# Attention stage of a two-layer kernel: GpSimd's pair sums and rows of ones cut per head, and the ones products moved ahead of the second cross product

## The chip, the cores and the metric

The program runs on one core of a Trainium2 chip. The metric is the device time of one execution in microseconds (us). The engines are PE (TensorE), DVE (VectorE), ACT (ScalarE) and POOL (GpSimd); SP is the queue that issues most DMAs.

## The reference

There are four stages, each reading the output of the one before, for 8 batches of 512 tokens of width 256: a cross attention with 16 heads, a feed-forward layer with ternary weights, a cross attention with 8 heads, and a feed-forward layer with GELU. The change touches the third alone:

```python
Q = split_heads(layernorm(x), 8) * 32 ** -0.5       # 512 queries, heads of depth 32
K, V = split_heads(memory[..., :256]), split_heads(memory[..., 256:])   # 1024 keys
logits = Q @ K.T + b + -1e30 * (1 - mask)
x = x + softmax(logits) @ V
```

## The kernel before, in words

The third stage is the function `cross_attention_8`. The eight heads of a batch form two groups of four (`GH = 4`), so there are N = 16 groups G. For a group the 1024 keys are walked in 8 key tiles (`kt`) of 128. Two kinds of scores are computed. First come the plain scores S (L1565), 16 per group, queries on the partitions: DVE takes their row maxima (`maximum`, L1803). Then the maxima are split into a high and a low part (`split_maxima`, L1815 and L1817), turned by PE (unit M) and copied by ACT as two more rows of the queries `qT`. Then come the cross scores X (L1610), keys on the partitions, two heads at a time, so two X units per key tile; the maxima go in with the contraction, for which the keys `kT` have two rows of ones (`kT[..][SPLIT:DEEP]`, L1518 and L1523). ACT takes the exponent (L1699) into `pT`, a ring of 4 key tiles.

`weighted_values` (L1623) multiplies `pT` of a key tile with V; it waits for both exponents of its tile. The denominators are the sums of `pT` over the keys. POOL adds the tiles pairwise (`add_pair`, L1514: one instruction over all four heads, 128 x 2048), and PE multiplies each sum with ones (`totals`, L1633), four times per group. Once per group `turn_back` (unit T) turns values and denominators, and DVE divides and adds the residual (`output`, L1823 to L1833). Four column blocks of 32 of the array hold the four heads in L1623 and L1633.

The order is written out by hand. The plain scores, the maxima and the turns of group G+1 or G+2 are interleaved into the key tiles of G by the table `FILL`; the ones products stand at the places of `TOTALS = {4: 0, 6: 1, 8: 2, 10: 3}`, that is at key tiles 4 and 6 and at tiles 0 and 2 of the next group. Units X, S, M, K (turn of keys), Q (turn of queries) and T share three PSUM slots in rotation: a unit may start when the unit three places before it has been read out. In key tile kt, PE's order is: first X, first FILL unit, `weighted_values` of kt-1, second X, second FILL unit, `totals` if due, third FILL unit.

```python
FILL = [
    [("S", 1, 0), ("S", 1, 1), ("S", 1, 2)],
    [("Q", 2, 0), ("S", 1, 3), ("S", 1, 4)],
    [("K", 2, 0), ("S", 1, 5), ("S", 1, 6)],
    [("S", 1, 7), ("S", 1, 8), ("S", 1, 9)],
    [("T", -1, 0), ("S", 1, 10)],
    [("M", 1, 0), ("S", 1, 11), ("S", 1, 12)],
    [("S", 1, 13), ("S", 1, 14)],
    [("S", 1, 15), ("M", 1, 1)],
]
```

On DVE, `split_maxima` of the first half stands at the start of kt 4, ahead of `output`; the second half stands at the end of kt 7, followed in even groups by `make_penalty` of the next batch (L1769 to L1776, an instruction each on the penalty row and on the small column `pen_key`). In odd groups kt 1 ends with `statistics` and kt 6 with `normalise_x` (L1762) of a later batch. At the stage's start DVE normalises the first batch while POOL writes the rows of ones: `kT[0]` before the root that the norm needs, `kT[1]` and `kT[2]` right after it. SP then packs keys: 8 DMAs of the high part (L1457), a wait for the low part, and 4 DMAs (L1461).

Of the kernel before, what the change touches and what calls it, by code (L numbers as in the profile page):

```python
# [15 lines left out]
F32 = mybir.dt.float32  # L16
# [19 lines left out]
def identity(nc, pool, ident, sem):  # L36

    nc.gpsimd.memset(ident[:, :], 0.0).then_inc(sem, 1)
    pool.wait_ge(sem, 1)
    nc.gpsimd.affine_select(out=ident[:, :], in_=ident[:, :], compare_op=ALU.not_equal, fill=1.0,  # L40
                            base=0, pattern=[[-1, P]], channel_multiplier=1).then_inc(sem, 1)
# [1257 lines left out]
def cross_attention_8(nc, batches, x2, ctx, mask, b_logit, x3):  # L1299
    HEADS, DH = 8, 32  # L1300
    GH = 4
    GROUPS = HEADS // GH
    GD = GH * DH
    SPLIT = 3 * DH
    DEEP = SPLIT + 2
    N = batches * GROUPS
    BIG = 3e38
    RING = 4
# [19 lines left out]
    def fill(G, kt):  # L1328
        return [(kind, G + ahead, n) for kind, ahead, n in FILL[kt] if 0 <= G + ahead < N]

    def tile(G, kt):
        return G * MT + kt
# [9 lines left out]
    def wait(eng, semaphore, value):  # L1342

        if value > 0:
            eng.wait_ge(semaphore, value)

    def totals_at(G, kt):

        for shift, of in ((kt, G), (kt + MT, G - 1)):
            if shift in TOTALS and 0 <= of < N:  # L1350
                return of, TOTALS[shift]
        return None

    with ExitStack() as es:
        def sb(name, shape, dt=F32):
            return es.enter_context(nc.sbuf_tensor("c_" + name, shape, dt))

        def sem(name):
            return es.enter_context(nc.semaphore("c_" + name))
# [13 lines left out]
        kT = [sb(f"kT{i}", [P, GH, M], F32R) for i in range(3)]  # L1373
# [4 lines left out]
        pT = [sb(f"pT{i}", [P, GH, S]) for i in range(RING)]  # L1378
        ps = [sb(f"ps{i}", [P, GH, S]) for i in range(2)]
# [7 lines left out]
        const_done, ones_done, b_loaded, x_loaded, mask_loaded = sem("const_done"), sem("ones_done"), sem("b_loaded"), sem("x_loaded"), sem("mask_loaded")  # L1387
# [4 lines left out]
        chain, stats_done, rstd_done, xn_done = sem("chain"), sem("stats_done"), sem("rstd_done"), sem("xn_done")  # L1392
        mask_chain, penalty_done = sem("mask_chain"), sem("penalty_done")
        m_high, m_ready, m_rows = sem("m_high"), sem("m_ready"), sem("m_rows")
        pv_step, ps_done, sums_done, copied = sem("pv_step"), sem("ps_done"), sem("sums_done"), sem("copied")
# [96 lines left out]
        @block.gpsimd  # L1492
        def _(pool):
            identity(nc, pool, ident, const_done)
            nc.gpsimd.memset(half[:, :, :], -0.5).then_inc(const_done, 1)
            nc.gpsimd.memset(ones[:, :], 1.0).then_inc(const_done, 1)
            for i in range(2):
                nc.gpsimd.memset(ml[i][:, :, :].bitcast(F32), 0.0).then_inc(const_done, 1)
            pool.wait_ge(const_done, 6)
            nc.gpsimd.tensor_scalar(identr[:, :], ident[:, :], 1.0, 0.0, ALU.mult, ALU.add).then_inc(const_done, 1)  # L1500

            def root(b):

                pool.wait_ge(stats_done, b + 1)
                nc.gpsimd.tensor_tensor(rstd[:, :, 0:1], mv[:, :, 1:2], half[:, :, :], ALU.pow).then_inc(rstd_done, 1)

            def add_pair(G, j):
                c = tile(G, 2 * j + 1)
                for kt in (2 * j, 2 * j + 1):
                    for pair in range(2):  # L1510
                        i, n = place["X", G, kt * 2 + pair]
                        pool.wait_ge(slot_free[i], n + 1)
                wait(pool, sums_done, G * PAIRS + j - 1)
                nc.gpsimd.tensor_tensor(ps[j % 2][:, :, :], pT[(c - 1) % RING][:, :, :], pT[c % RING][:, :, :], ALU.add  # L1514
                                        ).then_inc(ps_done, 1)

            pool.wait_ge(const_done, 7)
            nc.gpsimd.memset(kT[0][SPLIT:DEEP, :, :].bitcast(F32), 1.0).then_inc(ones_done, 1)  # L1518
            pool.wait_ge(ones_done, 1)
            root(0)  # L1520
            pool.wait_ge(rstd_done, 1)
            for i in (1, 2):
                nc.gpsimd.memset(kT[i][SPLIT:DEEP, :, :].bitcast(F32), 1.0).then_inc(ones_done, 1)  # L1523
            pool.wait_ge(ones_done, 3)
            root(1)
            for G in range(N):
                for j in range(PAIRS):
                    add_pair(G, j)
                    if j == 0 and G % 2 and (G + 3) // 2 < batches:
                        root((G + 3) // 2)  # L1530
# [3 lines left out]
        def _(pe):  # L1534
# [52 lines left out]
            def shared(unit):  # L1587
                kind, X, n = unit
                if kind == "S":
                    scores(X, n)  # L1590
                elif kind == "M":
                    turn_maxima(X, n)
                elif kind == "K":
                    turn_keys(X)
                elif kind == "Q":
                    turn_queries(X)
                else:
                    turn_back(X)

            def cross(G, kt, pair):  # L1600

                if kt == 0 and G < 3:
                    pe.wait_ge(ones_done, G + 1)
                if kt == 0:
                    i, turned = place["M", G, pair]
                    pe.wait_ge(slot_free[i], turned + 1)
                out, full = acquire(("X", G, kt * 2 + pair))
                for h in range(2):
                    e = 2 * pair + h
                    mm = nc.tensor.matmul(out[:, h * S:(h + 1) * S], kT[G % 3][0:DEEP, e, kt * P:(kt + 1) * P],  # L1610
                                          qT[G % 3][0:DEEP, e, :], start=True, stop=True)
                mm.then_inc(full, 1)

            def weighted_values(G, kt):

                for pair in range(2):
                    i, n = place["X", G, kt * 2 + pair]
                    pe.wait_ge(slot_free[i], n + 1)
                if kt == 0:
                    pe.wait_ge(v_loaded[G % 2], (G // 2) * 16 + 16)  # L1620
                    wait(pe, copied, G * 2 - 1)
                for e in range(GH):
                    mm = nc.tensor.matmul(pv[e * DH:(e + 1) * DH, :], v[G % 2][:, kt, e * DH:(e + 1) * DH],  # L1623
                                          pT[tile(G, kt) % RING][:, e, :], start=(kt == 0), stop=(kt == MT - 1))
                mm.then_inc(pv_step, 1)

            def totals(G, j):

                pe.wait_ge(ps_done, G * PAIRS + j + 1)
                if j == 0:  # L1630
                    wait(pe, copied, G * 2)
                for e in range(GH):
                    mm = nc.tensor.matmul(sm[e * DH:(e + 1) * DH, :], ones[:, :], ps[j % 2][:, e, :],  # L1633
                                          start=(j == 0), stop=(j == PAIRS - 1))
                mm.then_inc(sums_done, 1)

            pe.wait_ge(const_done, 7)
            for G in range(FIRST, N + 1):
                for kt in range(MT):
                    todo = fill(G, kt)  # L1640
                    if 0 <= G < N:
                        cross(G, kt, 0)
                    if todo:
                        shared(todo[0])
                    if kt and 0 <= G < N:
                        weighted_values(G, kt - 1)
                    if not kt and 0 <= G - 1:
                        weighted_values(G - 1, MT - 1)
                    if 0 <= G < N:
                        cross(G, kt, 1)  # L1650
                    for unit in todo[1:2]:
                        shared(unit)
                    if totals_at(G, kt):
                        totals(*totals_at(G, kt))
                    for unit in todo[2:]:
                        shared(unit)

# [476 lines left out]
```

## Time and profile before

| | |
|---|---|
| median of 3 runs | 4016.7 us (4004.76 to 4023.65) |
| profiled execution, time | 4023.55 us |
| its span, first to last instruction | 4021.7 us |
| PE busy over the span | 3540.1 us (88%) |
| DVE busy | 2639.2 us (66%) |
| ACT busy | 1794.5 us (45%) |
| POOL busy | 1254.6 us (31%) |
| third stage | from 3089.4 to about 3775.5 us of the span |

The shares are averages over four stages with different limits; the third stage has to be read in its own window. A busy share of PE is not PE at its peak, since matmuls are pipelined. In a timeline, the bracket behind a row is the idle time of the engine just before it, and what ended it.

### The profile page before, as it was taken

How to read it: one execution, taken by the hardware profiler on the slowest of the kernel's cores; microseconds unless marked ns; L12 is line 12 of the kernel's file. 1: busy time of each engine (PE TensorE's matmuls, PEld its weight loads, DVE VectorE, ACT ScalarE, POOL GpSimd, SP SyncE). 2: the span in 40 equal slices, each digit the busy share in tenths (PEclk: the TensorE clock that was granted, in tenths of full speed). 3: DMA queues.
4: the chain of work that ended last, by engine and by line, in shares of the span. 5: the costliest groups of instructions: out<-in, count | busy, mean ns of one | idle time of the engine just before them, and what ended most of it. 6: DMA issues, size and time to landing. Idle time of an engine off the chain costs nothing. (4 is left out here: it accounts for less than half of the span.)

```text
span 4021.7 us, 62869 instructions
## 1 busy us (share of the span) xinstructions
PE 3540.1 (88%) x21858; PEld 2578.9 (64%) x21874; DVE 2639.2 (66%) x4956; ACT 1794.5 (45%) x2730; POOL 1254.6 (31%) x878
## 2 busy tenths in 40 slices
PE   7999999999999999999999999998454898889688
PEld 6777777777777777777777777776232344334377
DVE  5765767566566756657666665674787777787444
ACT  3444445344444534444443444443343455555322
POOL 3322322323242232323223232321001244444422
PEclk9999999999999999999999999999697799999899
DMA  2000001000100100100010010000212534442111
GB/s 77 23 29 30 18 29 35 15 23 29 35 18 29 35 15 23 38 26 18 29 35 24 14 43 25 14 24 4 71 58 77 133 101 125 108 118 74 44 43 32
DMA packets 200163, 174.80 MB, mean 43 GB/s; under 512 B 21600, under 2 KB 177632, under 8 KB 199904
## 3 DMA queue, kind: packets, MB, share of 16 engines
q1 hardware_dynamic: 199328, 170.64, 14.8%
q8 instruction: 152, 2.49, 0.3%
q10 hardware_dynamic: 576, 0.79, 0.1%
q14 instruction: 107, 0.88, 0.1%
HBM read 116.86 MB, written 16.78 MB: 33 GB/s over the span
## 5 line engine op out<-in xcount | busy, mean ns | idle before, releaser
L716 DVE CUSTOM_DVE_ANT_0 a_scored<-a_slot,a_zero 128x1024 f32<-128x1024 f32 x512 | 626.4, 1223 | 672.9 <-PE a_slot L486 653.2
L637 ACT ACTIVATE a_probs<-a_scored,a_bias 128x1024 f32<-128x1024 f32 x512 | 591.2, 1155 | 488.3 <-DVE a_bias L720 487.7
L497 PE MATMUL a_tb<-a_ident,a_probs 128*128 128x128 f32 x4096 | 559.4, 279 | 88.8 <-DVE a_pt L726 76.7
L497 PEld LDWEIGHTS a_tb<-a_ident,a_probs 128*128 128x128 f32 x4096 | 488.7, 144 | 181.6 <-DVE a_pt L726 88.0
L513 PE MATMUL a_pv<-a_pt,a_v 128*64 128x256 f32 x4096 | 531.2, 397 | 2.7 <-issue 2.7
L340 POOL TENSOR_SCALAR a_kst<-a_k_raw 128x1024 fp32r<-128x1024 f32 x128 | 132.3, 1051 | 1243.4 <-ACT a_k_raw L619 1243.4
L1699 ACT ACTIVATE c_pT<-c_slot,c_pen_key 128x1024 f32<-128x1024 f32 x256 | 284.8, 1114 | 255.5 <-PE c_slot L1610 254.7
L1514 POOL TENSOR_TENSOR c_ps<-c_pT 128x2048 f32<-128x2048 f32 x64 | 294.1, 4596 | 334.5 <-ACT c_pT L1699 265.5
L643 ACT COPY a_pt<-a_tb 128x512 f32<-128x512 f32 x512 | 298.4, 583 | 221.2 <-PE a_tb L497 219.7
L1803 DVE CUSTOM_DVE_ANT_0 c_plain<-c_slot,c_penalty 128x1024 f32<-128x1024 f32 x256 | 305.8, 1221 | 120.8 <-PE c_slot L1565 100.3
L513 PEld LDWEIGHTS a_pv<-a_pt,a_v 128*64 128x64 f32 x4096 | 274.5, 140 | 162.5 <-issue 66.6
L726 DVE COPY a_pt<-a_tb 128x512 f32<-128x512 f32 x512 | 348.6, 681 | 40.4 <-PE a_tb L497 40.4
L413 PE MATMUL a_slot<-a_wvh,a_cTh 128*128 128x256 f32 x1024 | 295.3, 288 | 16.6 <-ACT a_q_raw L630 16.6
L414 PE MATMUL a_slot<-a_wvl,a_cTh 128*128 128x256 f32 x1024 | 289.6, 283 | 0.0
L415 PE MATMUL a_slot<-a_wvh,a_cTl 128*128 128x256 f32 x1024 | 289.4, 283 | 0.0
L742 DVE TENSOR_TENSOR a_kst<-a_k_raw,a_kst 64x1024 fp32r<-64x1024 f32 x128 | 253.0, 1977 | 4.0
L486 PE MATMUL a_slot<-a_kst,a_qs0h 128*128 128x512 f32 x512 | 222.5, 435 | 17.4 <-issue 16.0
L486 PE MATMUL a_slot<-a_kst,a_qs1h 128*128 128x512 f32 x512 | 221.9, 433 | 10.3 <-ACT a_q_raw L630 9.4
L413 PEld LDWEIGHTS a_slot<-a_wvh,a_cTh 128*128 128x128 f32 x1024 | 195.8, 191 | 35.7 <-issue 35.7
L413 PE MATMUL a_slot<-a_cTh,a_wkh 128*128 128x512 f32 x512 | 214.0, 418 | 1.9 <-issue 1.9
L486 PE MATMUL a_slot<-a_kst,a_qs0l 128*128 128x512 f32 x512 | 210.4, 411 | 0.0
L1610 PE MATMUL c_slot<-c_qT,c_kT 98*128 98x512 f32 x512 | 186.5, 447 | 25.8 <-DVE c_o L1826 13.4
(234 smaller groups left out, 6854.2 us busy)
## 6 DMA issues: line engine op xcount, KB each, us to landing
a_ctx_in<-in_ctx SPq DMA_DIRECT2D x32, 512.0 KB, 4.6
a_wk_raw<-in_L_xattn_Wkv SPq DMA_DIRECT2D x64, 256.0 KB, 2.8
a_wv_raw<-in_L_xattn_Wkv SPq DMA_DIRECT2D x32, 512.0 KB, 3.9
c_kT<-c_kh SPq DMA_DIRECT2D x128, 128.0 KB, 2.4
a_wq_raw<-in_L_xattn_Wq SPq DMA_DIRECT2D x64, 128.0 KB, 2.5
c_k_in<-in_ctx SPq DMA_DIRECT2D x16, 512.0 KB, 4.2
c_kT<-c_kl SPq DMA_DIRECT2D x64, 128.0 KB, 2.4
c_v<-in_ctx SPq DMA_DIRECT2D x16, 512.0 KB, 3.9
```

What stands on the lines that cost most here:

```text
L413: nc.tensor.matmul(out, a[0], b[0], start=start, stop=False)
L414: nc.tensor.matmul(out, a[0], b[1], start=False, stop=False)
L415: return nc.tensor.matmul(out, a[1], b[0], start=False, stop=stop)
L486: mm = nc.tensor.matmul(out[:, n * 512:(n + 1) * 512], qs[par][w][:, e, t * P:(t + 1) * P], kst[par][e][:, n * 512:(n + 1) * 512], start=( ...
L497: mm = nc.tensor.transpose(tb[k][:, j * P:(j + 1) * P], p[s % 2][:, m:m + P], ident[:, :])
L513: mm = nc.tensor.matmul(pv[h][e * DH:(e + 1) * DH, 0:HALF], v[:, k, col:col + DH], pt[h][:, e, k, :], start=(k == 0), stop=(k == MT - 1))
L637: nc.scalar.activation(p[s % 2][:, :], scored[s % 2][:, :], ACT.Exp, bias=bias[:, s:s + 1], scale=SCALE, accum_out=dsum[:, s:s + 1]).then_ ...
L643: nc.scalar.copy(pt[h][:, e, 0:4, t * P:(t + 1) * P], tb[0][:, :].rearrange("p (k q) -> p k q", k=4)).then_inc(tb_free[0], 1)
L716: nc.vector.tensor_tensor_reduce(scored[s % 2][:, :], src[:, :], zero[:, 0:1].to_broadcast([P, M]), 1.0, LEAST, ALU.add, ALU.max, rowmax[: ...
L726: nc.vector.tensor_copy(pt[h][:, e, 4:8, t * P:(t + 1) * P], tb[1][:, :].rearrange("p (k q) -> p k q", k=4)).then_inc(tb_free[1], 1)
L1514: nc.gpsimd.tensor_tensor(ps[j % 2][:, :, :], pT[(c - 1) % RING][:, :, :], pT[c % RING][:, :, :], ALU.add).then_inc(ps_done, 1)
L1803: nc.vector.tensor_tensor_reduce(plain[s % 2][:, :], src[:, :], penalty[:, :], 1.0, -BIG, ALU.add, ALU.max, top[X % 2][:, e, t:t + 1]).the ...
```

## The change

`add_pair` issues one addition per head (four of 128 x 512) in place of one of 128 x 2048, and signals after the last. The rows of ones of all three `kT` buffers are written after the first norm is done (`xn_done`), again one instruction per head: twelve of 2 x 1024 in place of three of 2 x 4096. On PE, `totals` moves from behind the second FILL unit to directly behind `weighted_values`, ahead of the second X.

```diff
-                nc.gpsimd.tensor_tensor(ps[j % 2][:, :, :], pT[(c - 1) % RING][:, :, :], pT[c % RING][:, :, :], ALU.add
-                                        ).then_inc(ps_done, 1)
+                for e in range(GH):
+                    ins = nc.gpsimd.tensor_tensor(ps[j % 2][:, e, :], pT[(c - 1) % RING][:, e, :], pT[c % RING][:, e, :],
+                                                  ALU.add)
+                ins.then_inc(ps_done, 1)
 
             pool.wait_ge(const_done, 7)
-            nc.gpsimd.memset(kT[0][SPLIT:DEEP, :, :].bitcast(F32), 1.0).then_inc(ones_done, 1)
-            pool.wait_ge(ones_done, 1)
             root(0)
-            pool.wait_ge(rstd_done, 1)
-            for i in (1, 2):
-                nc.gpsimd.memset(kT[i][SPLIT:DEEP, :, :].bitcast(F32), 1.0).then_inc(ones_done, 1)
+            pool.wait_ge(xn_done, 1)
+            for i in range(3):
+                for e in range(GH):
+                    ins = nc.gpsimd.memset(kT[i][SPLIT:DEEP, e, :].bitcast(F32), 1.0)
+                ins.then_inc(ones_done, 1)
             pool.wait_ge(ones_done, 3)
             root(1)
```

```diff
                     if not kt and 0 <= G - 1:
                         weighted_values(G - 1, MT - 1)
+                    if totals_at(G, kt):
+                        totals(*totals_at(G, kt))
                     if 0 <= G < N:
                         cross(G, kt, 1)
                     for unit in todo[1:2]:
                         shared(unit)
-                    if totals_at(G, kt):
-                        totals(*totals_at(G, kt))
                     for unit in todo[2:]:
                         shared(unit)
```

## Rows read from the trace of the kernel before

**Rows 1.** Busy time by stretch: span, then busy us of each engine, clock, DMA.
```profile
3302.00:3341.00 39.00, 36.53 (x206) 16.32 (x204) 28.89 (x50) 24.04 (x26) 20.80 (x5) 1.00 0.44 114
...
3353.20:3356.80 3.60, 3.60 (x16) 1.53 (x16) 1.73 (x3) 1.59 (x2) 0.00 (x0) 0.56 0.22 25
```

**Rows 2.** Timeline of PE, second turn of maxima (kt 7) of four groups: start, length.
```profile
3187.75 0.54 PE L1574 MATMUL c_slot<-c_identr,c_ml 128*128 128x128 f32 x4 [0.22 <-DVE c_ml L1817]
...
3308.42 0.54 PE L1574 MATMUL c_slot<-c_identr,c_ml 128*128 128x128 f32 x4 [0.59 <-DVE c_ml L1817]
...
3344.68 0.53 PE L1574 MATMUL c_slot<-c_identr,c_ml 128*128 128x128 f32 x4 [0.28 <-DVE c_ml L1817]
...
3734.41 0.53 PE L1574 MATMUL c_slot<-c_identr,c_ml 128*128 128x128 f32 x4 [0.28 <-DVE c_ml L1817]
```

**Rows 3.** Timeline of PE, from kt 3 to kt 5 of one group.
```profile
3325.02 0.74 PE L1610 MATMUL c_slot<-c_qT,c_kT 98*128 98x512 f32 x2
...
3326.97 0.73 PE L1610 MATMUL c_slot<-c_qT,c_kT 98*128 98x512 f32 x2 [0.28 <-ACT c_pT L1699]
...
3328.79 1.06 PE L1623 MATMUL c_pv<-c_pT,c_v 128*32 128x512 f32 x8
3329.78 0.73 PE L1610 MATMUL c_slot<-c_qT,c_kT 98*128 98x512 f32 x2
...
3330.90 1.06 PE L1633 MATMUL c_sm<-c_ps,c_ones 128*32 128x512 f32 x8
3332.93 0.73 PE L1610 MATMUL c_slot<-c_qT,c_kT 98*128 98x512 f32 x2 [0.96 <-DVE c_o L1826]
```

**Rows 4.** Timeline of ACT, the exponent of the X unit at 3325.02.
```profile
3325.80 1.11 ACT L1699 ACTIVATE c_pT<-c_slot,c_pen_key 128x1024 f32<-128x1024 f32 x1 [0.94 <-PE c_slot L1610]
```

**Rows 5.** Groups of instructions by shape, 3148 to 3762: busy us, mean ns, idle before.
```profile
L1815 DVE TENSOR_SCALAR c_ml<-c_top 128x8 fp32r<-128x8 f32 x30 | 48.6, 1621 | 1.3
L1776 DVE TENSOR_SCALAR c_pen_key<-c_pen_key,c_b_col 128x8 f32<-128x8 f32 x7 | 31.7, 4531 | 0.0
```

**Rows 6.** Timelines of DVE and POOL in the same groups.
```profile
3305.37 1.38 DVE L1762 TENSOR_SCALAR c_xn<-c_x_in,c_mv,c_rstd 128x256 f32<-128x256 f32 x4
...
3328.71 3.07 DVE L1815 TENSOR_SCALAR c_ml<-c_top 128x8 fp32r<-128x8 f32 x1
...
3346.01 4.53 DVE L1776 TENSOR_SCALAR c_pen_key<-c_pen_key,c_b_col 128x8 f32<-128x8 f32 x1
...
3327.17 4.57 POOL L1514 TENSOR_TENSOR c_ps<-c_pT 128x2048 f32<-128x2048 f32 x1 [4.85 <-ACT c_pT L1699]
...
3345.82 4.69 POOL L1514 TENSOR_TENSOR c_ps<-c_pT 128x2048 f32<-128x2048 f32 x1 [3.73 <-ACT c_pT L1699]
```

**Rows 7.** Timeline of PE, kt 0 and kt 2 of the group after.
```profile
3352.00 0.72 PE L1565 MATMUL c_slot<-c_kT,c_qT 96*128 96x512 f32 x2 [2.31 <-DVE c_top L1803]
...
3364.14 0.74 PE L1565 MATMUL c_slot<-c_kT,c_qT 96*128 96x512 f32 x2 [0.99 <-DVE c_kl L1784]
```

**Rows 8.** Timelines of POOL, DVE, SP's queue and PE at the stage's start.
```profile
3090.00 0.12 POOL L1496 MEMSET c_ones<- 128x32 f32 x1
...
3097.38 7.11 POOL L1523 MEMSET c_kT<- 2x4096 f32 x2
...
3097.36 7.92 DVE L1762 TENSOR_SCALAR c_xn<-c_x_in,c_mv,c_rstd 128x256 f32<-128x256 f32 x4 [1.22 <-POOL c_rstd L1505]
...
3100.96 3.68 DVE L1762 TENSOR_SCALAR c_xn<-c_x_in,c_mv,c_rstd 128x256 f32<-128x256 f32 x1
...
3109.29 6.06 SPq L1457 DMA_DIRECT2D c_kT<-c_kh  x8
...
3121.04 2.93 PE L1565 MATMUL c_slot<-c_kT,c_qT 96*128 96x512 f32 x6 [12.83 <-DMA c_kT<-c_kl]
```

**Rows 9.** Timeline of PE, the last group and its end.
```profile
3742.28 1.07 PE L1623 MATMUL c_pv<-c_pT,c_v 128*32 128x512 f32 x8 [0.83 <-ACT c_pT L1699]
...
3767.40 1.07 PE L1633 MATMUL c_sm<-c_ps,c_ones 128*32 128x512 f32 x8 [2.77 <-POOL c_ps L1514]
```

## The prediction, made before the kernel was built

> **What bounds the kernel now.** I read the page first, and from it only where the third stage lies. Its shares do not help: this stage is a sixth of the span. Then I asked for the busy time by stretch inside the stage: over 39 us of steady work PE is busy 36.53, DVE 28.89, ACT 24.04 and POOL 20.80, at full clock [rows 1]. So PE sets the pace and the time can only change through PE's idle time, its clock, or its order. Next came PE's timeline, for the period and the holes. The second turn of the maxima is a good mark: from group 0 (3187.75) to group 14 (3734.41) seven pairs of groups take 546.66 us, 78.09 us per pair [rows 2]. The two groups of a pair differ: the even one takes 36.26 us (3308.42 to 3344.68), so the odd one takes 41.8 us [rows 2]. The holes say why. In each group PE waits 0.96 us for DVE's `c_o` [rows 3]. After each even group it waits 2.31 us for a maximum and then runs at a lowered clock for some us: the stretch of 3.60 us has a granted clock of 0.56, that is mostly 1.2 GHz in place of 2.4 [rows 1, 7]. Two tiles later it waits 0.99 us for the low keys [rows 7]. Before the turn of the maxima it waits 0.59 us in the odd group and 0.28 us in the even [rows 2].
>
> The groups of instructions of DVE name the cause. L1815 writes 8 elements per partition and takes 1621 ns on average, 48.6 us in 30 of them; L1776 is as small and takes 4531 ns, 31.7 us in 7 [rows 5]. Beside POOL's timeline it is plain: L1815 starts at 3328.71 and lasts to 3331.78, POOL's sum of 4.57 us started at 3327.17 and ends at 3331.74; L1776 starts at 3346.01 and lasts to 3350.54, POOL's sum ends at 3350.51 [rows 6]. DVE stands still until POOL's instruction is over. The stage's start shows the same: four norm instructions take 7.92 us beside two memsets of 7.11 us together, and 1.38 us where no POOL instruction is in the way [rows 6, 8].
>
> Does DVE get its turn between two POOL instructions that follow each other? The four norms are the test. The first started at 3097.36, and the second starts at 3100.96, when the first memset (3.5 us) was over and the next one was already due [rows 8]. So yes: one VectorE instruction per gap. On this the whole forecast rests.
>
> **Part 1: rows of ones behind the norm.** The norm takes 1.38 us in place of 7.92 [rows 6, 8]: it ends 6.5 us earlier. What follows is a chain to the first plain scores: turns on PE, ACT's copies, SP's 8 DMAs (6.06 us), 4 more, and their landing at 3121.04 [rows 8]. Every link moves with the norm if its other inputs are there; the view of the DMA issues has the first keys and the mask landed ahead of the norm's new end, 3097.36 + 1.38 = 3098.7. What is new beside that chain: twelve memsets of about 7.11 / 8 = 0.89 us, plus a fixed part of at most 0.12 us (a memset of 32 elements takes that) [rows 8], 11 to 12 us of POOL from 3098.7 on. DVE must get its four penalty instructions, and then the low queries and keys, past them. Each of the four may wait one memset, so up to 4 x 1.0 us; the low keys are wanted only when SP's 8 DMAs have been issued, 6.06 us after the high keys [rows 8]. That cover is enough: 6.5 us gained, with 6.5 - 4 = 2.5 as the lower end if the cover fails. POOL's next job, the second root, comes long after.
>
> **Part 2: sums per head.** A sum of 4.57 us becomes four of about 1.14 us plus a fixed part. The trace has no small addition on POOL; the bounds are 0 and 0.12 us (the small memset) [rows 8], and I take 0.1, so 1.22 us each, 4.9 us in all. POOL has the time (20.80 of 39 us busy [rows 1]), and the product of tiles 0 and 1 comes at 3330.90, after the sum of tiles 2 and 3 has begun at 3327.17 [rows 3, 6], so a sum has over a key tile to spare, so PE does not feel it. DVE now waits for the end of one piece, at most 1.22 us.
>
> At kt 4: pieces end at 3328.39, 3329.61, 3330.83. L1815 (3328.71) gets through at 3329.8. L1817, which reads two operands from SBUF, may have to sit out one more piece, to 3331.0; then comes 0.28 for the reciprocal and 0.69 for `c_o`: 3330.8 to 3332.0, where PE wants the slot at 3330.90 + 0.99 = 3331.9 [rows 3]. So the hole of 0.96 us goes, or all but 0.1 of it. It is there in the 14 groups that have both a T unit and a successor: -13.4 us. The other end is 0.
> The Trainium skill (SBUF — State Buffer, "SBUF: two separate sides") says that the port pair shared by VectorE and GpSimd is held for a whole instruction, and that a VectorE instruction with two SBUF inputs contends too, though only with a GpSimd instruction that reads SBUF. By it L1817 does wait once more and the hole keeps some 0.1 us, 1.4 us in all; no row here shows L1817 meeting a sum.
>
> At the end of kt 7: L1776 waits for the first piece only, some 1.2 us in place of 4.53, so DVE is 3.3 us earlier. PE's hole was 2.31 us, so it goes entirely, and what is late next (the second X of kt 0, 1.1 us of slack) is not DVE. Seven times: -16.2 us. With the hole the lowered clock goes: 3.60 us at 0.56 is 2.0 us of work at full clock [rows 1], 1.6 us each, -11.2 us. Together -27.4; ends 0 and -30.
>
> At kt 1 of an odd group, a tiny instruction of `statistics` stands ahead of the low keys and meets the end of a sum. With pieces it waits between 0 and 1.2 us. Of the hole of 0.99 [rows 7] I take off half: 7 x 0.5 = -3.5 (ends 0 and -7).
>
> **Part 3: the ones products ahead of the second X.** Two effects. An X of 0.73 and an S unit behind it take 1.12 us (3329.78 to 3330.90), 0.56 each: they overlap their successor by 0.16. The values take 1.06 and are followed after 0.99, overlap 0.07 [rows 3]. Two blocks of the same form behind each other could overlap by 0.16 too: -0.09 x 64 = -5.8 us (ends 0 and -0.16 x 64 = -10).
>
> Against that, the second X starts 0.99 us later, and its exponent too. From the start of an X to the release of its slot it is 1.95 us: X at 3325.02, exponent from 3325.80 to 3326.91, next user at 3326.97 [rows 3, 4]. In tiles without a ones product two units stand between, 1.68 us, and PE waits 0.28 [rows 3]. In tiles 0, 2, 4 and 6 the ones product was a third unit behind the X and covered this wait; now it is ahead. So 0.27 us appears four times per group: in 15 groups 60 x 0.27 = +16.2 us. Ends: 0, and 0.99 each.
>
> In odd groups the late S unit of kt 6 has a consequence on DVE. The norm stands between the maximum of that S and the last one, takes 1.3 us, and then come the last maximum and the split. PE already waits 0.59 there [rows 2]. With the S unit 1 us later DVE starts it 1 us later, and the hole becomes about 1.5: +0.9 x 7 = +6.3 us.
>
> The last group has no S units and runs on the loop of X, exponent and values; PE waits 0.83 for the exponents in every second tile [rows 9]. With the X later the tiles with a ones product wait too: X, X and then values give 1.4 us where 1.95 are needed, +0.55 x 4 = +2.2. Its very last product waits for POOL's last sum [rows 9], which is 0.3 us longer: +0.3.
> For that last sum the Trainium skill (GPSIMD Engine Reference, "3.1 Elementwise — side-by-side cycle accounting") has a dispatch of about 156 ns for a VectorE instruction and two software hops, so more, on GpSimd; by 156 ns the three added instructions would cost 0.5 us there and nothing elsewhere.
>
> **Sum.** -6.5 - 13.4 - 27.4 - 3.5 - 5.8 + 16.2 + 6.3 + 2.5 = -31.6 us. The profiled execution took 4023.55 us (span 4021.7) and would take 3992.0. It lies 6.9 us above the median of the runs shown, which would go from 4016.7 to **3985.1 us**. The likeliest case's own range is 3975 to 3997, mostly from the 60 new waits.
>
> **Rivals.**
> A. The new waits do not appear, because with DVE ahead of PE something else in the ring is early enough: -31.6 - 16.2 - 6.3 = -54.1, 3963 us. For it: X has slack where a slot is free. Against: the 0.28 us is there wherever two units follow the X.
> B. The clock. The hole before the turn of the maxima in odd groups grows to 1.5 us; the hole of 2.31 was followed by the lower level [rows 1, 7], those of 0.96 and 0.99 not. If 1.5 is enough, 1.6 us come back 7 times, and if L1817 also keeps the hole of `c_o` half open, another 7: -31.6 + 11 + 7 = -13, 4003 us.
> C. VectorE does not get between the pieces. Four additions without waits between them keep the pair for 4.9 us, so L1815, L1776 and the rest stand as long as before or 0.3 us longer, and the gains of part 2 go: -6.5 - 5.8 + 25.0 + 21 x 0.3 = +19, 4036 us, slower than before. It decides if less than 12.7 us of the 44.3 of part 2 arrive. Against it stands the second norm's start between two memsets [rows 8]; for it only that memsets read nothing, and additions read twice.
> D. PE waits the whole 0.99 us at each of 64 ones products, because the loop PE, ACT, PE closes in every tile: 63.4 in place of 24.7: +7, 4024 us. Against: the slack after X in tiles with a ones product is over 0.7 us.
>
> **Chances.** Forecast 0.58, A 0.14, B 0.17, C 0.07, D 0.04. The range 3962 to 4010 holds the forecast, nearly all of A and B; C and D, the outer edge of A, and the spread of the medians (the three runs span 19 us) are left out. A change of 0.5% (20 us) is what a measurement tells from none. Faster by more: forecast, A and a little of B, 0.74. Within: most of B, D and half of C, 0.21. Slower: 0.05.
>
> **What would show it.** L1762's first four take 1.4 us and the first L1565 starts 6.5 us earlier after the stage's begin. L1776 has a mean near 1.2 us, L1815 under 0.7. The hole before L1565 on `c_top` is gone and the clock in the steady stage is 1.00 throughout; the mark of rows 2 repeats every 74.4 us. New: idle of 0.27 us before X or S on `c_pT` behind each ones product, and 1.5 us before the odd groups' turn of the maxima. I am wrong if L1776 still takes over 4 us (C), if the clock falls again near kt 7 (B), or if the pair takes 71 us (A).

## The result, and the profile after

The changed kernel takes 3979.4 us (median of 6 runs, 3973.5 to 3995.1), the kernel before 4014.3 us (6 runs). The ratio is 0.9925, with a 95% interval of 0.9903 to 0.9948: 30.1 us faster, with 21 to 39 in the interval. The forecast was 31.6 us.

The spans of the two profiled executions differ by 45.4 us (4021.7 and 3976.3), and this is not the effect. In 14 profiled executions the two stages ahead of the third, the same in all, ended between 3061.2 and 3089.4. So the third stage is compared by itself, from POOL's first memset of it (`c_ident`) to that of the fourth (`d_ident`). These rows answer a question by tile; behind the count stand the shortest, median and longest duration, and the start.

Before:

```profile
L38 POOL MEMSET c_ident<- x1: 204/204/204, 3089.4 to 3089.4; 128x128 f32 x1
...
L38 POOL MEMSET d_ident<- x1: 209/209/209, 3775.5 to 3775.5; 128x128 f32 x1
```

After:

```profile
L38 POOL MEMSET c_ident<- x1: 205/205/205, 3075.9 to 3075.9; 128x128 f32 x1
...
L38 POOL MEMSET d_ident<- x1: 210/210/210, 3731.9 to 3731.9; 128x128 f32 x1
```

From these starts the stage lasts 686.2 us before (unrounded; the rows above give 686.1) and 656.0 us after: 30.2 us less. Line numbers of the changed kernel are higher by 1 or 2 behind the sums: L1778 answers to L1776, L1817 to L1815, L1612 to L1610.

Rows that answer to [rows 5] are the groups by shape (busy us, mean ns, idle before). First one more group of the kernel before, the second instruction of the split:

```profile
L1817 DVE SCALAR_TENSOR_TENSOR c_ml<-c_top,c_ml 128x8 fp32r<-128x8 f32 x30 | 5.2, 173 | 1.0
```

and the kernel after:

```profile
L1515 POOL TENSOR_TENSOR c_ps<-c_pT 128x512 f32<-128x512 f32 x252 | 316.7, 1288 | 254.7 <-ACT c_pT L1701 254.7
...
L1819 DVE SCALAR_TENSOR_TENSOR c_ml<-c_top,c_ml 128x8 fp32r<-128x8 f32 x30 | 20.6, 687 | 1.0
...
L1817 DVE TENSOR_SCALAR c_ml<-c_top 128x8 fp32r<-128x8 f32 x30 | 17.9, 596 | 1.3
...
L1778 DVE TENSOR_SCALAR c_pen_key<-c_pen_key,c_b_col 128x8 f32<-128x8 f32 x7 | 8.8, 1251 | 0.0
```

L1778 stands still for one piece: 1251 ns in place of 4531. L1817 falls from 1621 to 596 ns, and L1819 behind it, 173 ns before, now averages 687. These means mix two places, the split at kt 4, which meets a sum, and the one at kt 7, which does not. At kt 4 (DVE's and POOL's timelines, kernel after):

```profile
3224.82 1.02 DVE L1817 TENSOR_SCALAR c_ml<-c_top 128x8 fp32r<-128x8 f32 x1
3225.87 1.20 DVE L1819 SCALAR_TENSOR_TENSOR c_ml<-c_top,c_ml 128x8 fp32r<-128x8 f32 x1
...
3223.28 4.99 POOL L1515 TENSOR_TENSOR c_ps<-c_pT 128x512 f32<-128x512 f32 x4 [5.27 <-ACT c_pT L1701]
```

L1817 sits out the rest of one piece and L1819 the whole of the next, where the kernel before had 3.07 us ([rows 6]) and 0.17. So DVE does get its turn between the pieces, one instruction at each end of a piece.

The stage's start, to be read against [rows 8] (timelines of DVE, POOL and PE, kernel after):

```profile
3084.05 1.38 DVE L1764 TENSOR_SCALAR c_xn<-c_x_in,c_mv,c_rstd 128x256 f32<-128x256 f32 x4 [1.22 <-POOL c_rstd L1505]
...
3085.49 11.88 POOL L1524 MEMSET c_kT<- 2x1024 f32 x12 [1.48 <-DVE c_xn L1764]
...
3101.12 2.93 PE L1567 MATMUL c_slot<-c_kT,c_qT 96*128 96x512 f32 x6 [12.75 <-DMA c_kT<-c_kl]
```

The norm takes 1.38 us in place of 7.92. The first plain scores start 3101.12 - 3075.9 = 25.2 us into the stage, before 31.7 us (unrounded, from 3121.04): 6.5 us.

PE's steady part, to be read against [rows 2, 3, 7] (timeline of PE, kernel after):

```profile
3165.61 0.54 PE L1576 MATMUL c_slot<-c_identr,c_ml 128*128 128x128 f32 x4 [0.23 <-DVE c_ml L1819]
...
3203.24 0.54 PE L1576 MATMUL c_slot<-c_identr,c_ml 128*128 128x128 f32 x4 [1.24 <-DVE c_ml L1819]
3203.62 0.69 PE L1612 MATMUL c_slot<-c_qT,c_kT 98*128 98x512 f32 x2
...
3204.71 1.06 PE L1625 MATMUL c_pv<-c_pT,c_v 128*32 128x512 f32 x8
3205.59 1.04 PE L1635 MATMUL c_sm<-c_ps,c_ones 128*32 128x512 f32 x8
3206.57 0.72 PE L1612 MATMUL c_slot<-c_qT,c_kT 98*128 98x512 f32 x2
...
3208.49 0.73 PE L1612 MATMUL c_slot<-c_qT,c_kT 98*128 98x512 f32 x2 [0.29 <-ACT c_pT L1701]
3209.31 0.63 PE L1556 MATMUL c_slot<-c_ident,c_xn 128*128 128x128 f32 x4
...
3212.80 0.73 PE L1612 MATMUL c_slot<-c_qT,c_kT 98*128 98x512 f32 x2 [0.26 <-ACT c_pT L1701]
...
3219.49 0.73 PE L1567 MATMUL c_slot<-c_kT,c_qT 96*128 96x512 f32 x2 [0.34 <-DVE c_top L1805]
...
3228.02 0.73 PE L1612 MATMUL c_slot<-c_qT,c_kT 98*128 98x512 f32 x2
...
3240.00 0.54 PE L1576 MATMUL c_slot<-c_identr,c_ml 128*128 128x128 f32 x4 [0.28 <-DVE c_ml L1819]
```

The first X of tile 5 (3228.02) has no wait for `c_o`: the hole of 0.96 us of [rows 3] is gone, and so is the one of 2.31 us of [rows 7]. The mark repeats after 74.39 us (3165.61 to 3240.00), before 78.09; this is one pair of groups, and the first six pairs of the kernel after take from 73.99 to 76.54 us. New are 0.29 us at 3208.49 on the exponent, 1.24 us before the odd group's turn of the maxima (before 0.59, [rows 2]), and 0.34 us at 3219.49 on a maximum, which the forecast did not have. (Such an idle time on a maximum stands in this group alone.) Values and ones product take 0.88 + 0.98 = 1.86 us side by side, against 2 x 0.99 apart.

The clock is not 1.00 throughout. Busy time by stretch of the kernel after, columns as in [rows 1], behind three of the holes of 1.24 us:

```profile
3277.60:3284.40 6.80, 6.55 (x30) 2.60 (x30) 1.77 (x3) 3.41 (x5) 4.97 (x4) 0.75 0.27 81
3427.10:3432.40 5.30, 5.01 (x31) 2.51 (x31) 1.82 (x3) 3.46 (x5) 5.01 (x4) 1.00 0.24 67
...
3577.70:3584.60 6.90, 6.63 (x31) 2.63 (x31) 1.80 (x3) 3.44 (x5) 4.97 (x4) 0.75 0.25 76
```

The same work takes 5.3 us with the clock at 1.00 and 6.8 to 6.9 where it fell for a part of the stretch. There are six holes of 1.24 us. The clock fell behind two of them, and behind one of 1.53 us on the low keys.

### The profile page after: what moved, and what is told of

It reads as the page before. It is cut to its first block and busy times, and to the rows that moved or that the text cites. A ratio compares the mean times of both kernels' runs of the same rounds, so it can differ in the third digit from the quotient of the medians.

```text
span 3976.3 us, 63086 instructions
## 1 busy us (share of the span) xinstructions
PE 3512.5 (88%) x21874; PEld 2565.9 (65%) x21874; DVE 2595.4 (65%) x4956; ACT 1793.4 (45%) x2730; POOL 1285.7 (32%) x1079
## 5 line engine op out<-in xcount | busy, mean ns | idle before, releaser
L1515 POOL TENSOR_TENSOR c_ps<-c_pT 128x512 f32<-128x512 f32 x256 | 321.7, 1288 | 282.9 <-ACT c_pT L1701 282.9
L486 PE MATMUL a_slot<-a_kst,a_qs1l 128*128 128x512 f32 x512 | 203.3, 397 | 0.0
```

Source lines behind the costliest of these rows:

```text
L486: mm = nc.tensor.matmul(out[:, n * 512:(n + 1) * 512], qs[par][w][:, e, t * P:(t + 1) * P], kst[par][e][:, n * 512:(n + 1) * 512], start=( ...
L1515: ins = nc.gpsimd.tensor_tensor(ps[j % 2][:, e, :], pT[(c - 1) % RING][:, e, :], pT[c % RING][:, e, :], ALU.add)
```

## The experiments

All times of the third stage are from one profiled execution each, from `c_ident` to `d_ident`; ratios are to the kernel before, timed on the same chip. Where the last column has no ratio, the kernel was timed once.

| kernel | stage, us | ratio (95% interval) |
|---|---|---|
| before | 686.2 | 1 |
| changed | 656.0 | 0.9925 (0.9903 to 0.9948) |
| e2, ones only | 675.7 | 0.9987 (0.9969 to 1.0005) |
| e4, sums only | 640.5 | 0.9907 (0.9886 to 0.9928) |
| e3, order only | 706.1 | 1.0069 (1.0046 to 1.0093) |
| e1, sums and ones | 633.0 | 0.9878 (0.9853 to 0.9903) |
| e5, two pieces | 653.0 | 0.9917 (0.9895 to 0.9938) |
| e6, eight pieces | 637.7 | 0.9882 (0.9859 to 0.9905) |
| e8, behind second X | 671.6 | 0.9958 (0.9940 to 0.9977) |
| e10, behind third unit | 646.7 | 0.9900 (0.9880 to 0.9921) |
| e7, norm at kt 4 | 633.0 | 0.9856 (0.9835 to 0.9877) |
| e12, changed, norm at kt 4 | 646.8 | none |
| e9, whole memsets | 636.1 | none |
| e13, moved at kt 4 and 6 | 642.5 | none |

A stage time comes from one execution, and e2 below shows one that moved 4 us beside its edit. So differences of a few us in the second column are read with the waits that make them up, or not at all. By the ratios the new order costs 0.0047 x 4014 = 19 us between e1 and the changed kernel, whose intervals just touch, and 28 us in e3, whose interval lies clear of 1.

**The parts by themselves.** First each of the three edits alone, and the two on POOL without the new order on PE.

e1_sums_and_ones, against the changed kernel:

```diff
-                    if totals_at(G, kt):
-                        totals(*totals_at(G, kt))
                     if 0 <= G < N:
                         cross(G, kt, 1)
                     for unit in todo[1:2]:
                         shared(unit)
+                    if totals_at(G, kt):
+                        totals(*totals_at(G, kt))
```

> The sums per head and the rows of ones behind the norm stay; the ones products stand where they stood before, behind the second FILL unit. The third stage (from POOL's first memset of it to that of the fourth) lasted 686.2 us before and 656.0 us after. Theory W (the new order costs waits): the 60 waits of 0.27 us on the exponent behind a ones product go (16), PE's hole at the odd groups' turn of the maxima shrinks from 1.25 to 0.6 us (7 x 0.65 = 4.6), the last group gives back 2 us, and 64 times 0.14 us of saved matmul overlap are lost (9): 656 - 16 - 4.6 - 2 + 9 = 642 us, some 14 us shorter than after, ratio to before about 0.989. Rival V (the adjacency of values and ones products is what helps): 656 + 9 = 665 us, ratio 0.995.

Measured: 633.0 us, 23.0 less than the changed kernel. The new order costs, and more than the 14 us that were expected. One even group of it, PE's timeline:

```profile
3203.24 0.53 PE L1576 MATMUL c_slot<-c_identr,c_ml 128*128 128x128 f32 x4 [0.95 <-DVE c_ml L1819]
3203.61 0.70 PE L1612 MATMUL c_slot<-c_qT,c_kT 98*128 98x512 f32 x2
...
3206.85 1.06 PE L1635 MATMUL c_sm<-c_ps,c_ones 128*32 128x512 f32 x8
...
3208.41 0.62 PE L1612 MATMUL c_slot<-c_qT,c_kT 98*128 98x512 f32 x2
3208.88 0.60 PE L1556 MATMUL c_slot<-c_ident,c_xn 128*128 128x128 f32 x4
...
3212.33 0.73 PE L1612 MATMUL c_slot<-c_qT,c_kT 98*128 98x512 f32 x2
...
3226.71 0.73 PE L1612 MATMUL c_slot<-c_qT,c_kT 98*128 98x512 f32 x2
...
3238.50 0.53 PE L1576 MATMUL c_slot<-c_identr,c_ml 128*128 128x128 f32 x4 [0.28 <-DVE c_ml L1819]
```

The first X of tiles 0, 1, 2 and 5 stands in both timelines. Tile 0 takes 4.80 us here and 4.87 in the changed kernel, where 0.29 us of waiting stands against the closer matmuls. Tile 1, in which no ones product was moved, takes 3.92 here and 4.31 there. From tile 2 to tile 5 it is 14.38 here and 15.22 there, from tile 5 to the mark 11.79 and 11.98. So of the 1.5 us by which the even group grew, 1.3 lie in tiles 0 to 4. In tile 1 the Q unit (L1556) starts 0.82 us behind the X in the changed kernel (3208.49 to 3209.31) and 0.47 us behind it in e1 (3208.41 to 3208.88). It needs the slot of the S unit behind the second X of tile 0, which now comes after the ones product, and so does its maximum. No idle time stands in the row, because PE's own is under 0.1 us: the rest of the 0.35 us is overlap between neighbours that is lost. The undisturbed odd group has the same 0.35.

The same happens in tile 3, and DVE's timeline shows how. Low keys and the next maxima (tiles 2 and 3), e1:

```profile
3215.36 1.23 DVE L1786 TENSOR_TENSOR c_kl<-c_slot,c_kh 128x1024 fp32r<-128x1024 f32 x1 [1.22 <-ACT c_kh L1673]
3216.85 1.23 DVE L1805 CUSTOM_DVE_ANT_0 c_plain<-c_slot,c_penalty 128x1024 f32<-128x1024 f32 x1 [0.27 <-DVE c_kl L1786]
```

and the changed kernel:

```profile
3215.84 1.23 DVE L1786 TENSOR_TENSOR c_kl<-c_slot,c_kh 128x1024 fp32r<-128x1024 f32 x1 [1.22 <-ACT c_kh L1673]
3218.20 1.22 DVE L1805 CUSTOM_DVE_ANT_0 c_plain<-c_slot,c_penalty 128x1024 f32<-128x1024 f32 x1 [1.14 <-PE c_slot L1567]
```

Between the low keys and the first maximum DVE idles 1.14 us in place of 0.27, because the ones product now stands ahead of that S unit too. Then three maxima follow each other without a gap, and PE waits for the first of them to start the unit three places on: the 0.34 us on `c_top` at 3219.49. In an undisturbed even group there is no such idle time, and that unit starts 0.73 us behind its X where e1 has 0.47.

One thing in e1 belongs to the sums and was not forecast. The hole before the odd groups' turn of the maxima is 0.95 us (first row of e1 above), 0.59 before ([rows 2]). DVE's and POOL's timelines of e1 ahead of it:

```profile
3199.84 1.73 DVE L1764 TENSOR_SCALAR c_xn<-c_x_in,c_mv,c_rstd 128x256 f32<-128x256 f32 x4
...
3195.41 5.04 POOL L1515 TENSOR_TENSOR c_ps<-c_pT 128x512 f32<-128x512 f32 x4 [4.31 <-ACT c_pT L1701]
```

The sum in four pieces takes 5.04 us, the norm behind it on DVE meets its last piece, and takes 1.73 us in place of 1.38.

e3_order_only, the same diff turned round, on the kernel before:

> The kernel before with the place of the ones products alone changed. Theory W: the waits of 0.27 us come, the overlap of 0.14 us too, but DVE's long standstills at kt 4 and kt 7 are there as before and take some of the new waits in: pair period 78.1 plus 0 to 2 us, stage 688 to 698 us, slower than before. Rival V: the overlap of 64 x 0.14 = 9 us decides, stage 677 us, faster than before.

Measured: 706.1 us, 19.9 longer, and 8 us above the upper end of the expectation. The standstills of DVE took in next to nothing of the new waits.

e4_sums_only, the first hunk of the change alone:

> The kernel before with the sums per head alone. Theory: DVE's standstills fall from 4.5 and 3.1 us to 1.2 and less; the holes of 0.96 and 2.31 us of PE and the lowered clock behind the latter go: 686.2 - 44 = 642 to 648 us, pair period about 72 us, clock 1.00 in the steady part. Rival: the parts give nothing without the new order of PE, because the ones product between the second FILL unit and the third delays PE by as much: 675 us or more.

Measured: 640.5 us, 45.7 less than before, where the parts of the forecast that belong to it sum to 13.4 + 27.4 + 3.5 - 0.3 = 44.0; by the ratio it is 37 us, with 29 to 46 in the interval. So this part alone is worth about as much as the whole change, or more.

e2_ones_only, the second hunk alone:

> The kernel before with the rows of ones alone changed (twelve memsets behind the norm). Theory: the norm takes 1.4 us, all of the start moves 6.5 us ahead, nothing else changes: stage 686.2 - 6.5 = 679.7 us, period of a pair of groups 78.1 us as before. Rival: the memsets hold up the penalty and the low keys, and 2.5 us or less is left: 684 us.

Measured: first scores after 25.1 us, 6.6 earlier; the stage is 675.7 us, 10.5 less. The other 4 us are not of this edit. Two of them lie in the first group, from its first X to its second turn of the maxima: 39.6 us before, 37.6 here, and 37.2 in e3, which does not touch the start. Another 1.4 us lie in one later pair of groups, where the clock stays at 1.00 behind the hole of 2.33 us (at 3576.5) that lowers it in every other pair of both kernels. The ratio (0.9987) cannot be told from 1 and from 6.5 us either.

**How long a piece may be.** e5 and e6 on top of e1:

```diff
-                for e in range(GH):
-                    ins = nc.gpsimd.tensor_tensor(ps[j % 2][:, e, :], pT[(c - 1) % RING][:, e, :], pT[c % RING][:, e, :],
+                for e in range(0, GH, 2):
+                    ins = nc.gpsimd.tensor_tensor(ps[j % 2][:, e:e + 2, :], pT[(c - 1) % RING][:, e:e + 2, :], pT[c % RING][:, e:e + 2, :],
```

> As e1_sums_and_ones (third stage 633.0 us), but the sums in two pieces of two heads, 128 x 1024, about 2.35 us each, in place of four. Theory (a standstill of DVE lasts to the end of the piece it meets, and the second instruction of the split, with two operands from SBUF, meets the next piece too): L1776's part falls only to 2.4 us, PE's hole there is 0 to 0.4 us; at kt 4 L1817 sits out the second piece, the turned values come as late as before, and the hole of 0.96 us returns in 14 groups: stage 633 + 13 to 16 = 646 to 649 us. Rival (what counts is only that the add is cut at all, DVE gets in at any cut): no hole at kt 4, stage 633 to 636 us.

Measured: 653.0 us. Waits of PE, and groups of DVE, of e5 (a wait's columns: total us, times, longest):

```profile
PE c_slot L1612 <- DVE c_o L1828: 12.5, 14, 0.9
...
PE c_slot L1567 <- DVE c_kl L1786: 6.8, 6, 1.2
```

```profile
L1819 DVE SCALAR_TENSOR_TENSOR c_ml<-c_top,c_ml 128x8 fp32r<-128x8 f32 x29 | 34.9, 1202 | 1.0
...
L1778 DVE TENSOR_SCALAR c_pen_key<-c_pen_key,c_b_col 128x8 f32<-128x8 f32 x7 | 16.5, 2353 | 0.0
```

The hole at kt 4 is back, in all 14 groups, and by the instruction that was named: L1819 (L1817 in the kernel before), 1202 ns on average and 2.3 us at kt 4, 687 ns and 1.2 us with four pieces. L1778 stands for 2353 ns, one piece of two heads. The 4 us above the expected time fit the low keys, 6.8 us of waits against 2.3 in e1.

e6 has eight pieces of 128 x 256 (each head in two halves):

> As e1_sums_and_ones (633.0 us), but eight pieces of 128 x 256 per sum. Each of four pieces took 1.29 us in the profile of the changed kernel, against 1.14 for a quarter of the whole sum, so the fixed part is about 0.14 us and a piece takes 0.7 us, the sum 5.7. Theory: what is left of the standstills at four pieces is off PE's path, so nothing more is gained: 630 to 635 us. Rival (finer is better in proportion): the rest of the holes before the turn of the maxima and the low keys goes too, 7 x 1 us and more: 625 us or less.

Measured: 637.7 us, 4.7 more than with four and 2.7 above the expected range, while the ratios of e6 and e1 (0.9882 and 0.9878) cannot be told apart. A piece takes 751 ns, so a sum 6.0 us; the waits before the turn of the maxima are 9.8 us against 8.1 in e1. The norm's four instructions, 407 ns each before and 489 in e1, meet more pieces (562 ns). Eight pieces gain nothing over four; that they lose is not shown.

**Where the ones product may stand.** e8 and e10 keep e1's cover behind the second X and shift the S units:

```diff
                     if 0 <= G < N:
                         cross(G, kt, 1)
+                    if totals_at(G, kt):
+                        totals(*totals_at(G, kt))
                     for unit in todo[1:2]:
                         shared(unit)
-                    if totals_at(G, kt):
-                        totals(*totals_at(G, kt))
```

> As e1_sums_and_ones (633.0 us), but the ones products directly behind the second X: X, ones, S, S. The exponent of the X is covered as in e1; the S units behind it come 1 us later to DVE, as in the changed kernel (656.0 us). Theory S (the part of the order's price that I had not counted is DVE: the maxima of kt 0 and kt 2 bunch, and the unit three places on, Q at kt 1 and S at kt 3, waits for a slot): 633 + about 0.6 us x 2 per group = 640 to 652 us. Rival E (all of the price is the exponent): 633 to 636 us.

Measured: 671.6 us, above the upper end of the expectation by 20. That the late S unit costs is shown: the waits for a slot that DVE has not read (`c_top`) are 14.6 us of PE's time, 0.4 in e1. But the largest part is another, in the odd groups (PE's and DVE's timelines, then the stretch behind it):

```profile
3283.91 0.53 PE L1576 MATMUL c_slot<-c_identr,c_ml 128*128 128x128 f32 x4 [2.75 <-DVE c_ml L1819]
...
3282.52 0.17 DVE L1817 TENSOR_SCALAR c_ml<-c_top 128x8 fp32r<-128x8 f32 x1
3282.72 1.13 DVE L1819 SCALAR_TENSOR_TENSOR c_ml<-c_top,c_ml 128x8 fp32r<-128x8 f32 x1
```

```profile
3283.90:3287.50 3.60, 3.58 (x16) 1.21 (x16) 1.23 (x2) 2.26 (x3) 3.60 (x3) 0.65 0.02 7
```

The split of the maxima, by now late, runs into the first piece of POOL's next sum; the hole becomes 2.75 us, and behind it the granted clock is 0.65, so PE pays twice. The hole is there in all six odd groups that have a norm, the lowered clock behind five of them. That is the chain which the kernel before had at the penalty, in another place and with a piece of 1.2 us.

e10 puts the ones product behind the third unit:

```diff
-                    if totals_at(G, kt):
-                        totals(*totals_at(G, kt))
                     for unit in todo[2:]:
                         shared(unit)
+                    if totals_at(G, kt):
+                        totals(*totals_at(G, kt))
```

> As e1_sums_and_ones (633.0 us), but the ones products behind the third FILL unit: X, S, S, ones. The exponent is covered as in e1, and the second S of kt 0 and kt 2 comes 1 us earlier to DVE. Theory S: DVE's lateness costs, so an earlier S gives something or nothing: 628 to 633 us. Rival E: the same, 633 us; if the early S only waits for its slot, PE stands before it and the time rises to 640 us.

Measured: 646.7 us, so neither theory's figure; the clause on the slot holds, with twice the price. Waits of PE in e10:

```profile
PE c_slot L1567 <- DVE c_kl L1786: 10.6, 13, 2.4
```

In e1 they are 2.3 us, so 8.3 of the 13.7 us are this wait. The third unit of tile 2 needs the slot of the turned keys, which DVE reads late; the ones product ahead of it had covered that wait. So its old place, between the second and third unit, covers two waits at once, that of the exponent and that of the low keys.

e13 moves only the ones products of tiles 4 and 6 behind the values:

```diff
+                    if kt >= 4 and totals_at(G, kt):
+                        totals(*totals_at(G, kt))
                     if 0 <= G < N:
                         cross(G, kt, 1)
...
-                    if totals_at(G, kt):
+                    if kt < 4 and totals_at(G, kt):
                         totals(*totals_at(G, kt))
```

> As e1_sums_and_ones (633.0 us), but the ones products of key tiles 4 and 6 directly behind the values as in the changed kernel, those of tiles 0 and 2 as before. Theory S (the larger part of the order's price of 23 us lies in tiles 0 to 3, where three FILL units follow and the maxima bunch): the odd and even groups get 0.2 us longer each, the odd turn of the maxima 0.3 us, the last group 1 to 2 us: 637 to 642 us. Rival E (the price is the exponent's wait, equal at all four places): half of 23, 644 us or more.

Measured: 642.5 us, 9.5 of the 23.0; it lies between the two. About 3 us of the 9.5 are the lowered clock, behind two holes of 1.24 to 1.26 us as in the changed kernel. So tiles 0 and 2 hold the larger share (13.5 us), less clearly than theory S had it, and from one execution.

**The norm and the maxima.** e7 on e1, e12 on the changed kernel:

```diff
-                        if kt == 6:
+                        if kt == 4:
                             normalise_x((G + 3) // 2)
```

> The changed kernel (656.0 us) with the norm at key tile 4. Theory: the hole of 1.25 us before the odd groups' turn of the maxima is the norm's, and goes to 0.28: 7 x 0.97 = 6.8, 649 us. Rival (the hole comes from the S unit being late and would be there anyway): 655 us or more.

Measured: 646.8 us. The waits on the split maxima fall from 10.0 to 4.2 us, which leaves 0.28 us each: the norm was the cause of the hole of 1.24. The gain is 9.2 us; the waits are 5.8 of it, and the clock, which is 1.00 behind all of these turns now, some 3.

> As e1_sums_and_ones (third stage 633.0 us), with one step more: the norm of the next batch stands on DVE at the end of key tile 4 of an odd group in place of tile 6. There DVE waits 1.4 us for a slot and POOL's sum is just over. Theory: the hole before the odd groups' turn of the maxima falls from 0.94 to 0.28 us, 7 times 0.66: stage 628 to 630 us, ratio to before about 0.987. Rival: the norm delays the maxima of tile 5 or meets POOL's sum of tiles 4 and 5 (four instructions, each can meet a piece), and the time stays or rises: 633 us or more.

Measured: ratio 0.9856, but the profiled stage is 633.0 us, the same as e1. The waits on the split maxima fell from 8.1 to 4.2 us; the odd group became 0.6 us shorter and the even one 0.3 us longer, and one group took 2.7 us more than its like (in e1 1.2), behind a hole of 1.41 us on the low keys with a lowered clock. That it is better than e1 is not shown: the intervals overlap. Both are faster than the kernel before and than the changed one.

**Whole memsets behind the norm.** e9 on e1:

```diff
-                for e in range(GH):
-                    ins = nc.gpsimd.memset(kT[i][SPLIT:DEEP, e, :].bitcast(F32), 1.0)
+                ins = nc.gpsimd.memset(kT[i][SPLIT:DEEP, :, :].bitcast(F32), 1.0)
```

> As e1_sums_and_ones (633.0 us, first plain scores 24.7 us after the stage's first memset), but the rows of ones behind the norm as three whole memsets of 3.5 us. Theory: the four penalty instructions of DVE now sit out up to three memsets of 3.5 us, which pushes the low queries and low keys back by 7 to 10 us, past SP's 8 DMAs (6 us), so 2 to 4 us come onto the path: first scores at 27 to 29 us, stage 635 to 637 us. Rival (only the place behind the norm matters, not the cutting): 24.7 us and 633 us.

Measured: first scores 27.2 us after the stage's start, 2.5 later than in e1, and 636.1 us in all. DVE's and SP's timelines of e9:

```profile
3093.91 3.58 DVE L1772 TENSOR_SCALAR c_pen_key<-c_mask_key 128x8 f32<-128x8 int32 x1
3097.52 3.96 DVE L1775 TENSOR_SCALAR c_penalty<-c_penalty,c_b_col 128x1024 f32<-128x1024 f32 x1
3101.41 3.56 DVE L1777 TENSOR_SCALAR c_pen_key<-c_pen_key,c_b_col 128x8 f32<-128x8 f32 x1
...
3097.40 5.81 SPq L1457 DMA_DIRECT2D c_kT<-c_kh  x8
3106.85 2.42 SPq L1461 DMA_DIRECT2D c_kT<-c_kl  x4
```

Three penalty instructions sit out a memset each, the low keys are ready at 3106.8, and SP, done with its 8 DMAs at 3103.2, waits 3.6 us. In the changed kernel they were ready in time. So both halves of that edit count: the place gives 6.5 us, and the cutting keeps 2.5 of them.

## Why the prediction was right or wrong

The time (3985.1 forecast, 3979.4 measured) and the gain (31.6, and 30.1 by the ratio or 30.2 in the stage) agree. The mechanism of parts 1 and 2 held; that of part 3 held in part, and that the sum is so close is luck. The parts:

- **The base of it, VectorE between two GpSimd instructions**: held. L1778 waits for one piece, with 4.6, 2.4, 1.29 and 0.75 us long pieces in turn 4531, 2353, 1251 and 703 ns. Rival C did not occur.
- **Part 1**: -6.5 forecast; the first scores are 6.5 us earlier in the changed kernel, 6.6 in e2. The cover that was named, SP's 8 DMAs, is what hid the penalty's waits; e9 shows it giving out.
- **Part 2**: -44.0 forecast with the clock and the longer last sum in it; the sums alone gave -45.7 in the stage and -37 by the ratio. The holes of `c_o` and of the penalty are gone, as is the lowered clock behind the latter. The hole on the low keys went from 6.3 to 3.3 us in total (-3.5 forecast). Its pieces take 1.29 us, not 1.22. The longer sum has an effect that the forecast put at nothing: the norm meets its last piece, and PE's hole before six turns of the maxima grows from 0.59 to 0.95 us (5.4 to 7.9 us of waits on the split maxima, before and e4). The stretch from the last mark to the stage's end grew by 1.5 us (41.1 to 42.6), not by 0.3.
- **Part 3**: the step that failed in its size. Forecast was +18.9 (-5.8, +16.2, +6.3, +2.2); in the stage the new order cost 23.0 (changed against e1) and 19.9 (e3 against before). The overlap was undersized: values and ones product take 1.86 us against 1.99, 0.13 each and 8 us for 64, not 5.8. So waits and clock together came to about 23.0 + 8 = 31 us, where 24.7 were forecast.
- **Part 3, the terms that were there**: none was too small. The wait on the exponent is 25.4 us in the list of PE's waits for X and S units over the whole stage, 11.7 in e1, so 13.7 against 16.2; at kt 4 the wait of 0.27 that I counted did not show. The last group took 44.8 us from the last mark to the stage's end, 42.5 in e1: +2.3 against +2.2. The hole at the odd groups is 1.24 us, near the 1.5 of the forecast, but it occurs six times and not seven, and it is 0.95 in e1 already: of the 6.3 us the order added only 1.8.
- **Part 3, the terms that were missing**: two mechanisms. One is DVE: with the product ahead of the second X, the S unit behind that X is 1 us late as well, its maxima bunch, and the unit three places on waits. I had followed the late X to its exponent, and the late S only at kt 6. From the starts of Q in tile 1 (0.35 us later in 14 groups) and of S in tile 3 (0.26 in 7 even groups) this is about 7 us, an estimate from one undisturbed pair of groups. The other is the clock: it fell behind two of the holes of 1.24 us, 2 x 1.6 us, which is rival B in a small part, and the group with the hole of 1.53 us on the low keys lost 1.3 us more than its like in e1. With the terms above that is some 29 of the 31 us; the rest stays open.

So the sum came out well because misses of opposite sign met: part 3 took 1 to 4 us more than forecast and part 2 gave 1.7 us more, and inside part 3 two terms that were too large (7 us together) and an overlap that was too small (2 us) stood against the two mechanisms that were missing. The forecast's own terms already said that part 3 by itself is a loss of 18.9 us; the change as a whole hides that, and only the experiments on its parts show it.

On the rule of the Trainium skill (SBUF — State Buffer, "SBUF: two separate sides"), that a VectorE instruction with two SBUF inputs also waits for a GpSimd instruction that reads SBUF: L1819 has two such inputs, and at kt 4 took 1.2 us with pieces of 1.29 us and 2.3 with pieces of 2.39, 0.17 where it met none. The trace agrees. The other rule, a dispatch of 156 ns for VectorE and more for GpSimd (the Trainium skill, GPSIMD Engine Reference, "3.1 Elementwise — side-by-side cycle accounting"), agrees too: 4 x 1288 - 4597 ns (the mean of the whole sum before) over three added instructions is 185 ns each.

## What to carry to other kernels

A tiny VectorE instruction that takes microseconds may be standing behind a GpSimd instruction, as all of them did here: lay the two timelines beside each other, and cut the long one so that a piece is shorter than the slack of what is held up. Finer pieces than four brought nothing here, and each one adds its fixed part to the sum. A product without urgency is a filler: its place is where PE would wait for a slot, and moving it for the sake of neighbours in the array gives 0.13 us and gives up the cover. A unit that starts late need not show an idle time in front of it, so compare starts with starts as well as the list of waits. When several edits go in together and the sum is good, time each one alone; here one of three cost 23 us of the 53 that the other two gave in the stage.

## What the runs showed of the hardware that was not expected

- Two blocks of the same form (four column blocks of 32, 8 matmuls) directly behind each other start 0.88 us apart, against 0.99 to a neighbour of another form.
- The granted clock behind an idle stretch of PE is not the same for the same hole: 1.00 behind most of the holes of 1.24 us of the kernel after, 0.75 over the next 6.8 us behind two of them; behind 2.31 and 2.75 us it was 0.56 and 0.65 in the stretches shown, but 1.00 behind one hole of 2.33 us in e2 and one of 2.75 us in e8 (at 3439.8), and 0.75 behind one of 1.17 us in e6.
- Cutting an instruction can create meetings that the whole one missed: the norm's instructions, 407 ns before, took 489 in e1 and 562 in e6, because the sum as a whole got longer.
